# A gated scan block with its feed-forward: three buffer sets for the sums of weights, and a later place for weight casts

**Trace summary.** One profiled execution on the slowest core, in us unless ns is written; L12 is line 12 of the kernel. 1 busy time (PEld: TensorE's weight loads), 2 busy tenths in 40 slices (PEclk: granted clock), 3 DMA queues, 4 the chain that ended last, 5 costly groups with the idle time before them and its releaser, 6 DMA issues.

```text
span 2909.2 us, 37661 instructions; the slowest of 8 cores (2896.7 to 2909.2 us)
## 1 busy us (share of the span) xinstructions
PE 2821.6 (97%) x13088; PEld 1273.2 (44%) x13088; DVE 1354.7 (47%) x2070; ACT 490.1 (17%) x764; POOL 239.9 (8%) x326
## 2 busy tenths in 40 slices
PE   6999788899999999999999999999999999999999
PEld 2444333344444444444444444444444444444444
DVE  1723444245544376545634366635544266635211
ACT  2321000013131100012231110012221110012110
POOL 2111000000100012200000012200000002200000
PEclk9999899999999999999999999999999999999999
DMA  9999997899644255544554245544454245444453
GB/s 173 185 185 178 201 193 195 202 232 218 210 149 142 80 150 154 175 147 159 179 182 153 79 138 152 168 156 158 167 195 166 78 123 152 152 147 156 150 184 102
DMA packets 128600, 470.20 MB, mean 162 GB/s; under 512 B 15840, under 2 KB 16096, under 8 KB 127712
## 3 DMA queue, kind: packets, MB, share of 16 engines
q1 hardware_dynamic: 107456, 379.69, 40.8%
q0 software_dynamic: 20960, 88.09, 17.8%
HBM read 469.82 MB, written 81.79 MB: 190 GB/s over the span
## 4 chain that ended last, share of the span: by engine, by line
PE 83%; DMA 11%; DVE 3%; issue 1%; POOL 0%; SPq 0%; ACT 0%; another core or an unknown queue 0%; DVEq 0%; ACTq 0%; POOLq 0%
PE pb L468 23%; PE pb L355 19%; PE pb L410 15%; PE pb L486 11%; PE pb L452 6%; PE pb L442 6%; DMA cw_s<-s_xn 5%; DMA s_w<-cw_o 3%; PE pb L425 3%; DMA s_x<-x 1%; DMA s_w<-dw_d 1%; DMA s_w<-dw_b 1%; DVE s_hs L586 0%; DVE s_sr L567 0%; DVE s_x L571 0%
## 5 line engine op out<-in xcount | busy, mean ns | idle before, releaser
L468 PE MATMUL pb<-s_xn,s_w 128*128 128x512 bf16 x3072 | 665.5, 379 | 0.0
L468 PEld LDWEIGHTS pb<-s_xn,s_w 128*128 128x128 bf16 x3072 | 300.6, 98 | 362.5
L410 PE MATMUL pb<-s_xn,s_w 128*128 128x512 bf16 x2048 | 442.8, 379 | 0.8 <-DVE s_xn L569 0.8
L486 PE MATMUL pb<-s_u,s_w 128*128 128x512 bf16 x1536 | 333.3, 379 | 0.0
L410 PEld LDWEIGHTS pb<-s_xn,s_w 128*128 128x128 bf16 x2048 | 200.4, 98 | 242.6 <-issue 1.2
L774 DVE SCALAR_TENSOR_TENSOR s_u<-pb,s_gb 128x512 bf16<-128x512 f32 x192 | 132.5, 692 | 362.7 <-PE pb L468 329.8
L425 PE MATMUL pb<-s_u,s_w 128*128 128x512 bf16 x1024 | 229.5, 388 | 34.8 <-DVE s_y L625 34.8
L442 PE MATMUL pb<-s_u,s_w 128*128 128x512 bf16 x1024 | 234.1, 382 | 11.1 <-DMA s_w<-cw_o 11.1
L729 DVE SCALAR_TENSOR_TENSOR s_u<-pb,s_bias,s_gb 128x512 bf16<-128x512 f32 x128 | 96.1, 751 | 319.2 <-ACT s_gb L895 319.2
L452 PE MATMUL pb<-s_y,s_w 128*128 128x512 bf16 x1024 | 231.4, 379 | 8.8 <-DMA s_w<-cw_o 6.2
L486 PEld LDWEIGHTS pb<-s_u,s_w 128*128 128x128 bf16 x1536 | 150.4, 98 | 181.2
(11 more groups left out here) (108 smaller groups left out, 2049.7 us busy)
## 6 DMA issues: line engine op xcount, KB each, us to landing
s_w<-cw_f SPq DMA_DIRECT2D x192, 512.0 KB, 4.1
s_w<-cw_s SPq DMA_DIRECT2D x168, 512.0 KB, 3.6
s_w<-cw_o SPq DMA_DIRECT2D x128, 512.0 KB, 4.2
s_w<-cw_n SPq DMA_DIRECT2D x96, 512.0 KB, 3.4
s_w<-cw_a SPq DMA_DIRECT2D x48, 512.0 KB, 4.2
s_w<-dw_b POOLq DMA_DIRECT2D x32, 512.0 KB, 20.2
y<-s_x POOLq DMA_DIRECT2D x56, 256.0 KB, 4.1
cw_f<-dw_f POOLq DMA_DIRECT2D x24, 512.0 KB, 23.3
```

The source lines that it names most:

```text
L410: mm = t.matmul(bank(b, i)[:], s_w[:, n % NS, 8 * i + k], s_xn[:, s, k], start=k == 0, stop=k == DK - 1)
L468: mm = t.matmul(bank(b, i)[:], s_w[:, n % NS, 8 * i + k], s_xn[:, s, k], start=k == 0, stop=k == DK - 1)
L486: mm = t.matmul(bank(b, i)[:], s_w[:, n % NS, tile % 16], h_v[:, k], start=k == 0, stop=k == HK - 1)
```

**Timings so far.**

| what | value |
|---|---|
| median of 3 executions | 2909.28 us (2907.86 to 2933.85) |
| the profiled execution, its own time | 2910.78 us |
| its span on the slowest core (core 3; the cores lie between 2896.7 and 2909.2) | 2909.2 us |
| TensorE busy | 97% of the span |
| VectorE / ScalarE / GpSimd busy | 47% / 17% / 8% |
| queue q1 (SyncE's transfers) | 379.69 MB in 40.8% of the 16 engines' span |
| queue q0 (GpSimd's transfers) | 88.09 MB in 17.8% of the 16 engines' span |
| first pass: stage B's products | begin at about 250 us, last ends between 514 and 521 us |
| first pass: out stage / first gate/up / first down | to 653 us / to 737 us / to 778 us |

**Task.**

```python
x0 = layernorm(x)
xn = rmsnorm(x0) * norm_w
u  = (xn @ in_w.T + in_b) * sigmoid(xn @ gate_w.T + gate_b)       # 1024 -> 2048
b, c, d = u @ b_w.T + b_b, u @ c_w.T + c_b, u @ d_w.T + d_b       # 2048 -> 2048 each
h_t = a * h_{t-1} + b_t                                           # scan over the tokens, a = exp(-softplus(a_log))
x1 = x + x0 + (c * h + d) @ out_w.T + out_b                       # 2048 -> 1024
z  = layernorm(x1)
y  = x1 + (silu(z @ Wg.T) * (z @ Wu.T)) @ Wd.T                    # int32 weights / 127, hidden 3072
```

**Modification.** There are three sets of buffers for the sums of weights (each in two pieces) in place of two. In a step of stage B `w_sums` runs behind the two y operations in place of ahead of them. SyncE stores the sums of a position after the raw weights of the next position, in place of two positions' sums after the raw weights of two further positions. Stage A's eight casts are those of the out weights (before: gate/up 0 to 7). Stage B has eight casts (gate/up 0 to 7), one for every fourth load (before: sixteen, one for every second load). The out stage has ten casts (before twelve), and the first gate/up stage has eighteen (before eight).

```diff
-        wsum = [s_xn[:].rearrange("p s k t -> p (s k t)")[:, 0:5 * QW], x_b(2)[:, 0:5 * QW]]
+        xn_q = s_xn[:].rearrange("p s k t -> p (s k t)")
+        wsum = [(xn_q[:, 0:2 * QW], xn_q[:, 2 * QW:5 * QW]), (x_b(2)[:, 0:2 * QW], x_b(2)[:, 2 * QW:5 * QW]),
+                (xn_q[:, 5 * QW:7 * QW], x_b(2)[:, 5 * QW:8 * QW])]
...
@@ def w_sums(j, i):
-                out = wsum[g % 2]
+                o2, o3 = wsum[g % 3]
...
-                if g >= 2:
-                    v.wait_ge(m_ws[g % 2], 32 * (g // 2))
-                v.tensor_add(out[:, 0:QW], w11, w12).then_inc(v_ws, 1)
+                if g >= 3:
+                    v.wait_ge(m_ws[g % 3], 32 * (g // 3))
+                v.tensor_add(o2[:, 0:QW], w11, w12).then_inc(v_ws, 1)
...
@@ def first_bc():
                         scan(m, row, s_gb[:, s], s_hs[:, s])
-                    w_sums(pos // 2, pos % 2)
                     for s in range(2):
                         m, b = 2 * pos + s, pair_b(pos, s)
                         v.wait_ge(p_b, 4 * pos + 3 + s)
                         v.scalar_tensor_tensor(y_v[:, s, row], bank(b, 1)[:], s_bias[:, 48 + row:49 + row],
                                                s_hs[:, s], ALU.add, ALU.mult).then_inc(v_y, 1)
+                    w_sums(pos // 2, pos % 2)
...
@@ def pool_program(g):
                 load(unit_a(0, j), dw_a[j])
                 if j % 2 == 1:
-                    cast(j // 2)
+                    cast_o(j // 2)
             for j in range(32):
                 load(unit_b(j // 2, j % 2), dw_b[2 * ROWS[j // 2] + j % 2])
-                if j % 2 == 1:
-                    cast(8 + j // 2)
-
-            g.wait_ge(m_ws[1], 32 * 8)
+                if j % 4 == 3:
+                    cast_f(j // 4)
+
+            for i in range(3):
+                g.wait_ge(m_ws[i], 32 * (6 if i == 0 else 5))
             for f in range(DK):
                 g.dma_start(s_x[:, 2, f], d_x[P * f:P * f + P, 2 * L:3 * L]).then_inc(m_x[f], 16)
+            for i in range(8, 18):
+                g.wait_ge(p_o, i - 7)
+                cast_f(i)
+            for i in range(18, 24):
+                g.wait_ge(p_f, 4 * (i - 18) + 2)
+                cast_f(i)
             for i in range(12):
-                g.wait_ge(p_o, i + 1)
-                cast(24 + i)
-            for i in range(8):
-                g.wait_ge(p_f, 4 * i + 2)
-                cast(36 + i)
+                g.wait_ge(p_f, 24 + 2 * i)
+                cast_n(i)
...
@@ def sp_program(q):
-            for j in range(9):
-                if j < 8:
-                    for pos in (2 * j, 2 * j + 1):
-                        for i in range(2):
-                            n, h = unit_b(pos, i), (7 * i + (2, 6)[pos % 2]) * QW
-                            q.wait_ge(m_d[n % NS], cast_val(n))
-                            q.dma_start(cw_s[j, :, h:h + QW],
-                                        s_w[:, n % NS, 8 * (pos % 2):8 * (pos % 2) + 8].rearrange(
-                                            "p k j -> p (k j)")).then_inc(m_wb[n % NS], 16)
-                if j >= 1:
-                    for i in range(2):
-                        save_sums(j - 1, i)
+            for pos in range(IK):
+                for i in range(2):
+                    n, h = unit_b(pos, i), (7 * i + (2, 6)[pos % 2]) * QW
+                    q.wait_ge(m_d[n % NS], cast_val(n))
+                    q.dma_start(cw_s[pos // 2, :, h:h + QW],
+                                s_w[:, n % NS, 8 * (pos % 2):8 * (pos % 2) + 8].rearrange(
+                                    "p k j -> p (k j)")).then_inc(m_wb[n % NS], 16)
+                if pos >= 1:
+                    save_sums((pos - 1) // 2, (pos - 1) % 2)
+            save_sums(7, 1)
```

More of the change, by code:

```diff
@@ L156, in build_nc @@
         m_co = [sem(f"m_co{i}") for i in range(2)]
-        m_ws = [sem(f"m_ws{i}") for i in range(2)]
+        m_ws = [sem(f"m_ws{i}") for i in range(3)]
         m_ye = [sem(f"m_ye{f}") for f in range(DK)]
@@ L578, in apply_2 @@
                     last_apply(norm_2(c))
+                    if c == 0:
+                        for i in range(3):
+                            v.wait_ge(m_ws[i], 32 * (6 if i == 0 else 5))
                     v.wait_ge(a_r, 2 * norm_2(c) + 2)
@@ L601, in w_sums @@
                 w11, w12, w21, w22 = w
-                if g >= 2:
-                    v.wait_ge(m_ws[g % 2], 32 * (g // 2))
-                v.tensor_add(out[:, 0:QW], w11, w12).then_inc(v_ws, 1)
[L605 to L608, removed]
+                if g >= 3:
+                    v.wait_ge(m_ws[g % 3], 32 * (g // 3))
+                v.tensor_add(o2[:, 0:QW], w11, w12).then_inc(v_ws, 1)
+                v.tensor_add(o2[:, QW:2 * QW], w21, w22).then_inc(v_ws, 1)
+                v.tensor_add(o3[:, 0:QW], w11, w22).then_inc(v_ws, 1)
+                v.tensor_sub(o3[:, QW:2 * QW], w12, w22).then_inc(v_ws, 1)
+                v.tensor_sub(o3[:, 2 * QW:3 * QW], w21, w11).then_inc(v_ws, 1)
             def first_bc():
@@ L1002, in load, with cast_o, cast_f, cast_n @@
                             src).then_inc(m_d[n % NS], 16)
[L1004 to L1013, removed]
+            def cast_o(i):
+                g.dma_start(cw_o[2 * i + 1], dw_o[i]).then_inc(m_co[i // 4], 16)
+            def cast_f(i):
+                g.dma_start(cw_f[i], dw_f[i]).then_inc(m_cf[i // 4], 16)
+            def cast_n(i):
+                g.dma_start(cw_n[i], dw_n[i]).then_inc(m_cn[i // 4], 16)
             def multiply(p):
@@ L1034, in pool_program @@
                 if j % 2 == 1:
-                    cast(j // 2)
+                    cast_o(j // 2)
             for j in range(32):
                 load(unit_b(j // 2, j % 2), dw_b[2 * ROWS[j // 2] + j % 2])
-                if j % 2 == 1:
-                    cast(8 + j // 2)
-            g.wait_ge(m_ws[1], 32 * 8)
+                if j % 4 == 3:
+                    cast_f(j // 4)
+            for i in range(3):
+                g.wait_ge(m_ws[i], 32 * (6 if i == 0 else 5))
             for f in range(DK):
                 g.dma_start(s_x[:, 2, f], d_x[P * f:P * f + P, 2 * L:3 * L]).then_inc(m_x[f], 16)
-            for i in range(12):
-                g.wait_ge(p_o, i + 1)
-                cast(24 + i)
-            for i in range(8):
-                g.wait_ge(p_f, 4 * i + 2)
-                cast(36 + i)
+            for i in range(8, 18):
[4 more added lines that the diff above has]
+                cast_f(i)
+            for i in range(12):
+                g.wait_ge(p_f, 24 + 2 * i)
+                cast_n(i)
             for c in range(NC - 1):
@@ L1101, in save_sums @@
                 h = 7 * i * QW
-                q.dma_start(cw_s[j, :, h:h + 2 * QW], wsum[g % 2][:, 0:2 * QW]).then_inc(m_ws[g % 2], 16)
+                q.dma_start(cw_s[j, :, h:h + 2 * QW], wsum[g % 3][0]).then_inc(m_ws[g % 3], 16)
                 q.dma_start(cw_s[j, :, h + 3 * QW:h + 6 * QW],
-                            wsum[g % 2][:, 2 * QW:5 * QW]).then_inc(m_ws[g % 2], 16)
-            for j in range(9):
-                if j < 8:
-                    for pos in (2 * j, 2 * j + 1):
-                        for i in range(2):
-                            n, h = unit_b(pos, i), (7 * i + (2, 6)[pos % 2]) * QW
-                            q.wait_ge(m_d[n % NS], cast_val(n))
-                            q.dma_start(cw_s[j, :, h:h + QW],
-                                        s_w[:, n % NS, 8 * (pos % 2):8 * (pos % 2) + 8].rearrange(
-                                            "p k j -> p (k j)")).then_inc(m_wb[n % NS], 16)
-                if j >= 1:
-                    for i in range(2):
-                        save_sums(j - 1, i)
+                            wsum[g % 3][1]).then_inc(m_ws[g % 3], 16)
+            for pos in range(IK):
[8 more added lines that the diff above has]
+            save_sums(7, 1)
             for p in range(NP):
@@ L1123, in sp_program @@
                     if p == 1:
-                        for m in m_ws:
-                            q.wait_ge(m, 32 * 8)
+                        for i in range(3):
+                            q.wait_ge(m_ws[i], 32 * (6 if i == 0 else 5))
                     for j in range(8):
```

**Effect.** Change in run time: -0.34%.

The changed kernel takes 2902.16 us (median of 20 executions) where the kernel before takes 2912.57 us in the same comparison: ratio 0.9966, 95% interval 0.9954 to 0.9978, about 10 us faster. The profiled execution took 2904.87 us, with spans of 2888.3 to 2903.3 us by core. The medians count every execution; the ratios here leave out those in which the cores of one die, or of both, ran slower together.

The account below looks back on a forecast made before the run. In the first pass's stage B and out stage, TensorE was held not the only limit: it waited for y and out weights, then ran slower. 50 - 5 - 12 = 33 us off 2909 gave 2876 us, range 2848 to 2904.

Parts of the forecast that it names:

- the term of -12 us for the room in gate/up: First gate/up stage: ten casts move into it, bring its DMA share of 0.70 near full, and cost 12 us of weight waits.
- Stage B, +50 us: First pass's stage B: all 35 us of waits for y and 15 of 24 us of slower clock come back, 50 us.
- the 24 us of slower clock: First pass's stage B and out stage: clock at 0.86 and 0.95 after TensorE's stops, costing about 14 + 5 + 5 us.
- The reason given for stage B: Stage B: y no longer stands behind the sums, and a set has three steps to be stored, cutting the wait chain.
- The end of stage B, -5 us: End of stage B: last sums follow the last y and out loads queue behind their store, costing 5 us.
- The strongest way to the other side: First gate/up stage: eighteen casts hold up its loads and the clock falls, 45 us and more, ending near 2930 us.

**Why the prediction was wrong.**

The forecast was 2876 us, 33 us faster, made of +50 us in the first pass's stage B, -5 us at its end and -12 us in the first gate/up stage. Measured: 2902.16 us against 2912.57 us, 10 us faster, just inside the stated range and a third of the gain.

The main cause of the measured outcome: of 43.1 us that stage B won, the first gate/up stage gave back 29.1 us, because ten more casts were put into it than its DMA time could carry. It took 112.4 us in place of 83.3 us, 24.7 us of it waits for its own weights and 4.4 us a slower clock behind them. With the casts put back in their old places and the rest kept, the stage took 83.3 us again; with the casts moved and the rest put back, 112.3 us. With the twelve down casts turned into plain copies that write as many bytes, read half as many, convert nothing and are issued behind the same products, its waits fell from 24.7 to 9.9 us. The slower clock is seen in the two stretches right behind the waits, 0.63 and 0.83, which cost 5.6 x 0.37 + 12.4 x 0.17 = 4 us (us; busy PE, PEld, DVE, ACT, POOL; PEclk, DMA share, GB/s):

```profile
695.80:701.40 5.60, 5.59 (x16) 1.98 (x16) 0.00 (x0) 1.12 (x2) 0.00 (x0) 0.63 0.95 117
...
716.26:728.70 12.44, 12.44 (x49) 5.17 (x50) 4.63 (x7) 4.19 (x7) 0.97 (x2) 0.83 1.29 324
```

**The step that failed** is the term of -12 us for the room in gate/up: "a share of 0.70 at 218 GB/s", with ten casts on top making it near full for 12 us of waits. It measured 29.1 us. Two things were wrong. First, the window of 700 to 800 us from which 0.70 was read is mostly not that stage, which ran from 653 to 736 us. In its own window the kernel before shows

```profile
653.00:736.00 83.00, 83.00 (x386) 37.62 (x385) 45.05 (x69) 29.00 (x46) 3.89 (x8) 1.00 0.93 213
```

so 0.07 of 83 us, 6 us, were free. Second, a cast was given no price in the engines' time. Over the whole kernel before, GpSimd's queue takes 17.8% of 2909 us for 88 MB, 5.9 us for a MB, and SyncE's 40.8% for 380 MB, 3.1 us. By that, known before the change, the 5.24 MB of ten casts ask for 31 us against 6 us of room; by the stage's rate of 213 GB/s they would seem to ask for 25 us. The two queues over exactly the gate/up stage (packets, MB, share of the 16 engines), before, from 653.14 to 736.46 us, and after, from 616.26 to 728.7 us:

```profile
q1 hardware_dynamic: 3707, 13.47, 56.7%
q0 software_dynamic: 256, 4.19, 35.5%
...
q0 software_dynamic: 527, 8.88, 63.9%
q1 hardware_dynamic: 3023, 11.03, 36.5%
```

GpSimd's queue, with the casts, went from 29.6 to 71.8 us of all the engines, 42 us more. SyncE's queue took 6 us less, because 2.4 MB of its loads slipped out of the stage; the down stage behind it carried 7.85 MB of that queue after 5.77 MB before. 42 us, less these 6 and the 6 us of room, leave 30 us, and the stage grew by 29.1 us.

**Stage B, +50 us,** was to be all 35 us of waits for y and 15 of the 24 us of slower clock that three windows of 100 us showed. The waits were right: 34.8 us vanished. The clock gave 8.3 us and not 15, 43.1 us in all. The windows count a low clock also where TensorE stood still, and there it costs nothing beyond the wait. The kernel before in its three waits:

```profile
308.44:323.40 14.96, 0.00 (x1) 0.03 (x1) 3.91 (x7) 0.00 (x0) 0.26 (x1) 0.59 0.84 288
381.30:391.50 10.20, 0.00 (x0) 0.03 (x1) 3.90 (x7) 0.00 (x0) 0.26 (x1) 0.75 1.03 341
449.40:459.00 9.60, 0.04 (x2) 0.04 (x2) 3.92 (x7) 0.00 (x0) 0.27 (x1) 0.77 1.03 284
```

The granted clock over the whole of stage B was 0.93, 18 us missing of 264; 11 of them lie in these waits. The third of the windows, 500 to 600 us, belongs for the most part to the out stage, whose waits the change did not remove.

The reason given for stage B, that y no longer stands behind the sums and that a third set leaves them more time to be stored, was the smaller half of it. The prediction named the eight casts fewer and gave them nothing. With only the sets, the sums and the stores changed, stage B took 239.8 us in place of 260.1 us (medians of the eight cores) and still waited 10.0 to 17.8 us for y; with only the casts changed it took 230.5 us and waited 1.6 to 12.1 us; only both reached 221.2 us, with TensorE never idle. With sixteen casts in stage B a store of sums took 44.4 us to land and the sums waited 83.8 us for a free set, even with three; with eight casts it took 19.8 us and they waited for none. That the full 35 us came back was in that part luck: the prediction's own mechanism alone would have left 15.1 us of them on the slowest core.

**The end of stage B, -5 us.** Right. The last sums behind the last y let the first out load go 5 us after stage B, and out took 6.0 us longer. With that one set put ahead of y again the wait for the first out unit was 7.89 us, against 12.77 us on the same chip.

**The strongest way to the other side** was told as the gate/up stage held up by its casts for 45 us or more, 2930 us. It was the right mechanism, and 29 us of it came. With the measured 43, 6 and 29 us in place of 50, 5 and 12 the prediction's own sum gives 2909 - 43 + 6 + 29 = 2901 us. That is no forecast, but it shows that the sum had the right terms and that no large one was missing.

**What to carry to other kernels.**

Work moved out of a full stretch has to be priced in the stretch that receives it, in a window cut exactly to that stage: free DMA time is the stage's length times one minus its share, and a cast's price is its queue's share times the window over its bytes, not its bytes over the mean rate. Look at two causes of one wait together, and on all cores: here the sets with the later sums and a lighter DMA load each removed more than half of the waits for y (32.3 us before, 13.7 and 6.7 us with either alone, by the medians of the cores), and only both removed the rest. A slower clock seen in a window that holds a wait must not be added to the wait in full. When an operation is moved behind another to unblock one engine, look at its last repetition, where the next stage's loads may stand behind it.

**What the runs showed of the hardware.**

The full DMA engines were not shared evenly between the queues. After the change, from 650 to 700 us, GpSimd's queue moved 314 packets in 88.8% of 16 x 50 us, 2.26 us and 16.4 KB each; SyncE's queue 493 packets in 14.1%, 0.23 us and 3.6 KB each. So SyncE's queue passed 1.6 packets for each one of the other and got a seventh of the time, while its loads took 49.1 us. The Trainium skill, "DMA: Bandwidth & Descriptors", section "Queues, rings and completion order", says that each engine takes the queues for which it has work in turn, a whole packet at a time. By that rule, one packet for one, SyncE's queue would get 0.23 / (0.23 + 2.26) = 9% of the time (an estimate from the packet times above, if the packets that the profile counts are those of the rule, which no run here shows); the trace has 14%, more than that but of the same order.

Plain copies saved less than I had expected. The copies from memory to memory on GpSimd's queue took 367 packets in 79.8% of the window from 650 to 700 us, 1.74 us and 17.1 KB each, and 6.4 us for a MB written, against 8.6 us for the casts, which convert and read twice as much. So such a copy is itself costly beside a load's 3.9 us for a MB (14.1% of 50 us for 1.79 MB). The price of a cast also moves with the load beside it: over the whole gate/up stage it was 7.1 us for a MB before (35.5% of 83.3 us for 4.19 MB) and 8.1 us after the change (63.9% of 112.4 us for 8.88 MB).
